# Weighing on VectorE, a later ReLU and sum, and half-size loads of the W pairs

**Profiler page.** How to read it: one execution, slowest core, us unless ns; L and a number is a source line. 1 busy time by engine, 2 the same in 40 slices (tenths; PEclk the granted TensorE clock), 3 DMA queues, 4 the chain that set the end, 5 groups by cost and what they waited for, 6 DMA issues and landing times.

```text
span 1117.1 us, 13719 instructions
## 1 busy us (share of the span) xinstructions
PE 876.7 (78%) x4304; PEld 410.7 (37%) x4304; DVE 819.6 (73%) x1850; ACT 744.9 (67%) x1090; POOL 470.2 (42%) x469
## 2 busy tenths in 40 slices
PE   7878658977797878977789667977789778987565
PEld 3434523432343333433334323433344324443111
DVE  6744379599686897589676996689775997665664
ACT  5434126857588566957578575866668666888796
POOL 3451245325642554425542465425643354434222
PEclk9989678978999889979889999998889989987779
DMA  8644666778767885869747986778857787546563
GB/s 319 250 144 161 254 235 244 269 278 325 278 230 303 309 333 210 302 261 336 299 165 281 368 305 236 292 267 332 300 197 288 291 325 287 189 153 224 208 237 120
DMA packets 49785, 290.64 MB, mean 260 GB/s; under 512 B 5536, under 2 KB 7712, under 8 KB 23072
## 3 DMA queue, kind: packets, MB, share of 16 engines
q1 hardware_dynamic: 49712, 289.76, 69.6%
HBM read 285.54 MB, written 4.19 MB: 259 GB/s over the span
## 4 chain that ended last, share of the span: by engine, by line
issue 30%; PE 21%; DVE 20%; POOL 17%; DMA 7%; ACT 4%; POOLq 0%; SPq 0%; ACTq 0%; DVEq 0%
PE acc L958 7%; POOL weighed L361 7%; DVE k_rows L456 6%; DVE k_rows L465 5%; DMA pair<-adj_pairs 5%; DVE adjt L537 4%; POOL deg_inv L334 3%; PE acc L859 3%; POOL scaled L351 3%; POOL left L394 2%; PE work L914 2%; PE work L1004 2%; POOL left L389 2%; PE work L837 2%; PE work L904 1%
## 5 line engine op out<-in xcount | busy, mean ns | idle before, releaser
L958 PE MATMUL acc<-adjt,weighed 128*64 128x512 f32 x1024 | 298.6, 706 | 109.0 <-POOL weighed L361 109.0
L674 ACT ACTIVATE left<-work 128x512 f32<-128x512 f32 (+3 forms) x288 | 149.1, 523 | 204.8 <-PE work L837 203.9
L361 POOL TENSOR_SCALAR weighed<-hidden,total_sum 128x64 f32<-128x64 f32 x128 | 148.8, 1163 | 321.6 <-DVE total_sum L570 307.3
L741 ACT ACTIVATE adjt<-adjt,edge 128x2048 f32<-128x2048 f32 x128 | 255.6, 1997 | 41.4 <-DVE low_b L539 41.4
L749 ACT ACTIVATE adjt<-adjt,shift 128x2048 f32<-128x2048 f32 x128 | 256.0, 2000 | 4.3
L334 POOL TENSOR_TENSOR deg_inv<-deg,minus_half 128x1 f32<-128x1 f32 x128 | 114.2, 893 | 273.0 <-DVE deg L478 270.9
L859 PE MATMUL acc<-left,scaled 128*64 128x512 f32 (+3 forms) x576 | 168.8, 556 | 33.6 <-POOL scaled L351 33.6
L837 PE MATMUL work<-cst,k_rows 128*128 128x128 f32 x960 | 150.1, 290 | 55.0 <-DVE deg_part L465 48.9
L859 PE MATMUL acc<-k_rows,scaled 128*64 128x512 f32 (+3 forms) x640 | 188.1, 587 | 3.6 <-POOL scaled L351 3.6
L456 DVE TENSOR_TENSOR k_rows<-pair 128x1024 f32<-128x1024 f32 (+1 forms) x192 | 176.9, 944 | 18.6 <-PE work L837 9.7
L465 DVE CUSTOM_DVE_ANT_0 k_rows<-k_rows,gate 128x1024 f32<-128x1024 f32 (+1 forms) x192 | 185.3, 990 | 2.5 <-ACT gate L793 0.3
(11 more groups left out here) (71 smaller groups left out, 723.3 us busy)
## 6 DMA issues: line engine op xcount, KB each, us to landing
adjt<-adj_t SPq DMA_DIRECT2D x128, 1024.0 KB, 5.0
pair<-adj_pairs SPq DMA_DIRECT2D x80, 1024.0 KB, 7.5
pair<-adj_pairs SPq DMA_DIRECT2D x16, 896.0 KB, 6.0
pair<-adj_pairs SPq DMA_DIRECT2D x16, 768.0 KB, 7.0
pair<-adj_pairs SPq DMA_DIRECT2D x16, 640.0 KB, 3.7
pair<-adj_pairs SPq DMA_DIRECT2D x16, 512.0 KB, 3.6
pair<-adj_pairs SPq DMA_DIRECT2D x16, 384.0 KB, 3.6
x_norm<-x_rows SPq DMA_DIRECT2D x8, 512.0 KB, 8.2
```

Source lines behind the costliest of these rows:

```text
L361: nc.gpsimd.tensor_scalar(weighed[j % 2][:, :], hidden[:, j * CH:(j + 1) * CH], total_inv[:, j:j + 1], None, ALU.mult).then_inc(s_hz, 1)
L674: nc.scalar.activation(left[:, at:at + w], bank(k)[:, 0:w], ACT.Identity, accum_out=deg_part[:, 6 * r + 2 + g:6 * r + 3 + g]).then_inc(s_d ...
L741: nc.scalar.activation(a, a, ACT.Prelu, bias=edges_of[b % 2][:, j:j + 1], scale=-1.0, alpha=STEEP).then_inc(s_steep, 1)
L958: m = pe.matmul(chunk_of(acc1, q), weighed[j % 2][:, :], adjt[j % ADJT_SLOTS][:, q * CHUNK:(q + 1) * CHUNK], start=(j == 0), stop=False)
```

**Starting point.**

| | before |
|---|---|
| median of 3 runs | 1109.33 us (1104.61 to 1109.52) |
| the profiled execution's own time, and its span | 1118.89 us, 1117.1 us |
| busy: PE, DVE, ACT, POOL | 876.7, 819.6, 744.9, 470.2 us |
| POOL weighing (L361) | 148.8 us, 128 of 1163 ns |
| DVE sums of W pairs (L456) | 176.9 us, 192 of 944 ns |
| mean granted TensorE clock | 0.901 of full speed |
| DMA | 290.64 MB, mean 260 GB/s |

**Computes.**

```python
# layer 0, h = relu(layernorm(x)), A = sigmoid(U @ U.T) (shared by all batches)
K = 0.5 * (W + W^T) * A ; deg = max(K.sum(-1), 1e-12) ; d = rsqrt(deg)
x = x + w_scale * (d[:, None] * K * d[None, :]) @ h
# layer 1, h = relu(layernorm(x)) @ W1
e  = leaky(h) @ a[:64] (per row) + leaky(h) @ a[64:] (per column)
dj = 0.8 * adj + 0.2 * e
x  = x + relu(softmax(where(dj > 0, dj, -1e12), axis=1) @ h)
```

**Change tried.**

- The weighing goes from POOL to DVE, right behind the clamp and the inverse of the sum, and these three now stand together. In steps 8 to 15 they stand between the sums of W and W^T and the gating of the row; in steps with two rows of layer 0, between the two.
- The ReLU and sum that finish a batch go from its end to step 1 of the next batch, behind that step's logits and shift, and the store goes with them.
- The pairs of W and W^T are loaded and summed in pieces of up to 4 blocks into six slots of half the size (40 pieces per batch instead of 24). Gating stays at up to 8 blocks.

```diff
-PAIR_SLOTS = 3
+PAIR_SLOTS = 6
+LOAD = 4
+LOADS = [(r, c, min(c + LOAD, TILES)) for r in range(TILES) for c in range(r, TILES, LOAD)]
-        pair = [sb(f"pair{i}", 2 * UNIT * P) for i in range(PAIR_SLOTS)]
+        pair = [sb(f"pair{i}", 2 * LOAD * P) for i in range(PAIR_SLOTS)]
 ...
 @block.sync, step
+                    if j == 1 and b > 0:
+                        store(b - 1)
 ...
 @block.gpsimd, step
-                    if j >= 2:
-                        weigh(b, j - 2)
                     for n, r in rows_of(b, j):
                         row(n, r)
 ...
-                weigh(b, TILES - 2)
                 lone(b)
-                weigh(b, TILES - 1)
 ...
 @block.vector
-            def total(b, j):
+            def weigh(b, j):
                 dve.wait_ge(s_e, TILES * b + j + 1)
                 nc.vector.tensor_scalar(total_sum[:, j:j + 1], total_sum[:, j:j + 1], TINY, None,
                                         ALU.max).then_inc(s_z1, 1)
-
-            def invert(b, j):
                 dve.wait_ge(s_z1, TILES * b + j + 1)
                 nc.vector.reciprocal(total_inv[:, j:j + 1], total_sum[:, j:j + 1]).then_inc(s_z, 1)
+                dve.wait_ge(s_z, TILES * b + j + 1)
+                if j == 0:
+                    dve.wait_ge(s_drained, WORK_AT[b, "nodes"] + 2)
+                if j >= 2:
+                    dve.wait_ge(s_mm1, TILES * b + j - 1)
+                nc.vector.tensor_scalar(weighed[j % 2][:, :], hidden[:, j * CH:(j + 1) * CH],
+                                        total_inv[:, j:j + 1], None, ALU.mult).then_inc(s_hz, 1)
 ...
 step
-                    if j >= 2:
-                        invert(b, j - 2)
                     logits(b, j)
                     shifts(b, j)
+                    if j == 1 and b > 0:
+                        finish(b - 1)
 ...
-                    for n, r in rows:
+                    made = MAKE_NEXT_AT.get(j, []) if more else []
+                    for n, r in rows[:1]:
                         if UNIT <= r < TILES:
                             make_row(n, r)
                         if 1 <= r <= TILES:
                             degree(n, r - 1)
 ...
-                    if more:
-                        for r in MAKE_NEXT_AT.get(j, []):
-                            make_row(b + 2, r)
+                    for r in made:
+                        sum_row(b + 2, r)
+                    weigh(b, j - 1)
+                    for r in made:
+                        gate_row(b + 2, r)
+                    for n, r in rows[1:]:
+                        if UNIT <= r < TILES:
+                            make_row(n, r)
+                        if 1 <= r <= TILES:
+                            degree(n, r - 1)
 ...
-                    total(b, j - 1)
-                invert(b, TILES - 2)
                 if l0:
                     logits(b + 1, 0)
-                total(b, TILES - 1)
-                invert(b, TILES - 1)
+                weigh(b, TILES - 1)
                 if l0:
                     shifts(b + 1, 0)
                 if l0:
                     hidden_out(b + 1)
-                finish(b)
+                else:
+                    finish(b)
```

More of the change, by code:

```diff
@@ L41 @@
 UNITS_OF = [[n for n, (row, _, _) in enumerate(UNITS) if row == r] for r in range(TILES)]
-PAIR_SLOTS = 3
+PAIR_SLOTS = 6
+LOAD = 4
+LOADS = [(r, c, min(c + LOAD, TILES)) for r in range(TILES) for c in range(r, TILES, LOAD)]
+LOADS_OF = [[n for n, (row, _, _) in enumerate(LOADS) if row == r] for r in range(TILES)]
 ADJT_SLOTS = 4
-assert len(UNITS) % PAIR_SLOTS == 0 and TILES % ADJT_SLOTS == 0
-PAIR_AT = np.cumsum([0] + [2 * (c1 - c0) * P for _, c0, c1 in UNITS]).tolist()
+assert TILES % ADJT_SLOTS == 0
+PAIR_AT = np.cumsum([0] + [2 * (c1 - c0) * P for _, c0, c1 in LOADS]).tolist()
 PAIR_ROW = PAIR_AT[-1]
@@ L102, with loads_of_rows @@
 MAKE_NEXT_AT = {8: [0], 9: [1], 10: [2], 11: [3], 12: [4], 13: [5], 14: [6], 15: [7]}
-def units_of_rows(rows):
-    return [n for r in rows for n in UNITS_OF[r]]
+def loads_of_rows(rows):
+    return [n for r in rows for n in LOADS_OF[r]]
 J_RESID, J_CENTER, J_HIDDEN, J_COLUMNS, J_STD, J_EDGE, J_NEXT = 8, 9, 10, 11, 11, 13, 11
@@ L246, in load_pair, with load_pairs_behind @@
             def load_pair(b, n):
[L247 to L254, removed]
+                slot = (len(LOADS) * b + n) % PAIR_SLOTS
+                sp.dma_start(pair[slot][:, 0:PAIR_AT[n + 1] - PAIR_AT[n]],
+                             pairs[b, :, PAIR_AT[n]:PAIR_AT[n + 1]]).then_inc(s_pair[slot], 16)
+            def load_pairs_behind(b, loads, last):
+                for n in loads:
+                    if n + PAIR_SLOTS < len(LOADS):
+                        sp.wait_ge(s_sum, len(LOADS) * b + n + 1)
                         load_pair(b, n + PAIR_SLOTS)
                     elif not last:
-                        sp.wait_ge(s_sum, len(UNITS) * b + n + 1)
-                        load_pair(b + 1, n + PAIR_SLOTS - len(UNITS))
+                        sp.wait_ge(s_sum, len(LOADS) * b + n + 1)
+                        load_pair(b + 1, n + PAIR_SLOTS - len(LOADS))
             def load_adjt(b, j):
@@ L287, in step @@
                     if l0:
-                        load_pairs_behind(b + 1, units_of_rows(r for r in ROWS_AT.get(j, []) if UNIT <= r < TILES), not more)
+                        load_pairs_behind(b + 1, loads_of_rows(r for r in ROWS_AT.get(j, []) if UNIT <= r < TILES), not more)
+                    if j == 1 and b > 0:
+                        store(b - 1)
                     if j >= 2:
@@ L291, in step @@
                     if more:
-                        load_pairs_behind(b + 2, units_of_rows(MAKE_NEXT_AT.get(j, [])), False)
+                        load_pairs_behind(b + 2, loads_of_rows(MAKE_NEXT_AT.get(j, [])), False)
                     if j == 4 and l0 and b > 0:
@@ L299, in step, with store @@
                     load_adjt_behind(b, TILES - 1, False)
+            def store(b):
                 sp.wait_ge(s_out, b + 1)
@@ L311, in _ @@
             load_xt(0)
-            load_pairs_behind(0, range(len(UNITS)), False)
-            load_pairs_behind(1, UNITS_OF[0], False)
+            load_pairs_behind(0, range(len(LOADS)), False)
+            load_pairs_behind(1, LOADS_OF[0], False)
             for j in range(ADJT_SLOTS):
@@ L316, in _ @@
             load_xt(1)
-            load_pairs_behind(1, units_of_rows([1, 2]), False)
+            load_pairs_behind(1, loads_of_rows([1, 2]), False)
             load_x(2)
-            load_pairs_behind(1, units_of_rows(range(3, UNIT)), False)
+            load_pairs_behind(1, loads_of_rows(range(3, UNIT)), False)
             for b in range(BATCH - 2):
@@ L323, in _ @@
             step(BATCH - 1, False, False)
+            store(BATCH - 1)
             sp.wait_ge(s_stored, 16 * BATCH)
@@ L352, in scale_row @@
                                         deg_inv[:, r:r + 1], 0.0, ALU.mult, ALU.max).then_inc(s_scaled, 1)
[L354 to L358, removed]
-                if j >= 2:
-                    pool.wait_ge(s_mm1, TILES * b + j - 1)
-                nc.gpsimd.tensor_scalar(weighed[j % 2][:, :], hidden[:, j * CH:(j + 1) * CH],
-                                        total_inv[:, j:j + 1], None, ALU.mult).then_inc(s_hz, 1)
             def center(n):
@@ L439, in _, with sum_row @@
         def _(dve):
[L440 to L444, removed]
+            def sum_row(b, r):
+                for n in LOADS_OF[r]:
+                    _, c0, c1 = LOADS[n]
+                    if r == UNIT and c0 == r:
                         dve.wait_ge(s_filled, turned_by(b, UNIT - 1))
-                    if r >= UNIT:
+                    if r >= UNIT and c0 == r:
                         dve.wait_ge(s_mm0, TILES * b + r - UNIT + 1)
@@ L452, in make_row, with gate_row @@
                         dve.wait_ge(s_mm0, TILES * b)
-                    dve.wait_ge(s_pair[n % PAIR_SLOTS], 16 * (len(UNITS) // PAIR_SLOTS * b + n // PAIR_SLOTS + 1))
+                    g = len(LOADS) * b + n
+                    dve.wait_ge(s_pair[g % PAIR_SLOTS], 16 * (g // PAIR_SLOTS + 1))
                     at, w = K_AT[r] + (c0 - r) * P, (c1 - c0) * P
-                    p = pair[n % PAIR_SLOTS]
+                    p = pair[g % PAIR_SLOTS]
                     nc.vector.tensor_tensor(k_rows[:, at:at + w], p[:, 0:w], p[:, w:2 * w], ALU.add).then_inc(s_sum, 1)
+            def gate_row(b, r):
                 for n in UNITS_OF[r]:
                     _, c0, c1 = UNITS[n]
-                    dve.wait_ge(s_sum, len(UNITS) * b + n + 1)
+                    made = [m for m in LOADS_OF[r] if LOADS[m][2] <= c1]
+                    dve.wait_ge(s_sum, len(LOADS) * b + made[-1] + 1)
                     if b == 0:
@@ L467, in make_row @@
                                                    deg_part[:, col:col + 1]).then_inc(s_k, 1)
+            def make_row(b, r):
+                sum_row(b, r)
+                gate_row(b, r)
             def degree(b, r):
```

(2 more changed lines are left out.)

**Outcome.** Faster: a run takes 3.8% less time than it did.

The changed kernel takes 1064.24 us (median of 4 runs, 1062.92 to 1065.5); the kernel before took 1106.97 us beside it (1100.88 to 1109.52). The ratio is 0.9622, 95% interval 0.9576 to 0.9667: about 43 us are gone.

A forecast was written before the change was run, and what follows sets the result against it. VectorE was taken to set the pace in steps 8 to 15, TensorE to be fullest in steps 1 to 7. Per batch -3 - 4 + 3 = -4 us, about 28 over seven boundaries: 1081, stated as 1083 us, range 1058 to 1110.

The forecast's parts named there:

- -3 us in steps 1 to 7: Steps 1 to 7 of a batch: TensorE has only 8 us idle per batch and gets 3 of them back.
- -4 at the batch's end: Batch's end: VectorE's waits of 3.73 us (last weighing) and 2.38 us (last product) go; 4 of the 6 us counted.
- +3 in steps 8 to 15: Steps 8 to 15: VectorE, the limit there, gets 1.6 us of added sums and 1.6 us of weighings per batch.
- The change takes that link from GpSimd's queue: TensorE's layer-1 product waits 109.0 us in all for GpSimd's weighing, which also holds up the scaling of layer-0 rows.
- The way to the other side: VectorE's busiest steps: three small operations each wait 1 us more, 56 us lost, about 1137 us; slower by over 0.5%: 0.15.

**Why the prediction was right, and for the wrong reason.**

The forecast was 1083 us, 26 us less than 1109; measured were 1064 us, 43 us less than the kernel before beside it (1107). The direction and the range held, the main reason given did not. The forecast was a sum of three terms per batch: -3 us in steps 1 to 7, -4 at the batch's end, +3 in steps 8 to 15. From the logits of one tile to those of another (the first work of each step on VectorE), the traces show -1.7, -6.1 and +0.2 us in their place. A gain and a cost that were both put too high cancelled in the sum; that is luck.

**The main cause is the order of VectorE's instructions, not the engine of the weighing.** With the new order alone (clamp and inverse ahead of the gating or of the second row, the ReLU and sum in the next batch), weighing still on GpSimd and loads still whole, the kernel took 1063.8 us, 0.9587 of before. With the weighing on VectorE alone, in the old order, it took 1110.0 us, 1.001 of before (interval 0.997 to 1.005), though at a lower granted clock (0.898 on average, against 0.916 in the runs of the kernel before beside it). Once the order is new the engine is worth little: with the weighing put back alone the changed kernel took 2.4 us more, no clear difference, and with whole loads 6.5 us more (1063.8 against 1057.3).

**"The change takes that link from GpSimd's queue": the step that failed.** The prediction put TensorE's 109 us of waiting for weighed rows down to GpSimd's queue, and gave 3 us per batch for it in steps 1 to 7. But a shorter wait did not make a shorter time: with the weighing on VectorE in the old place the wait fell to 71.6 us and the time stayed; with the weighing put back on GpSimd in the new order it rose from 38 to 60 us, and the time hardly moved. Part of the wait was never GpSimd's: the clamp and the inverse that release the weighing stood behind a whole row's gating in VectorE's queue, and with the new order alone the wait was 64.6 us with the weighing still on GpSimd. The gain in steps 1 to 7 was small: from the logits of tile 1 to those of tile 8 it was 1.7 us, and part of that is a lower clock in two of the five batches before (0.91); the one batch that ran at full clock took 47.6 us, against 47.3 after, where the ReLU and sum (1.2 us) now lie among these steps. The Trainium skill, "GPSIMD Engine Reference", section "Performance versus the Vector engine", has a float32 add of 2048 columns 1.96 times as slow on GpSimd as on VectorE; the traces agree in direction (1163 against 317 ns for a weighing), and little of the time hung on it.

**The batch's end was named rightly and sized too small.** The prediction counted 4 of the 6 us that VectorE idled there, 3.73 us for the last weighing and 2.38 us for the last product. From the logits of tile 15 to those of tile 1 of the next batch the time fell from 20.5 to 14.4 us, by 6.1. This too is the order: with the order alone the end took 15.2 us, with the weighing on VectorE alone 20.9, since VectorE then waited for TensorE instead (2.09 and 2.91 us at one end). TensorE's chain shortened as well: with clamp, inverse and weighing put back behind the gating, TensorE stood still 2.63 us for the weighing of tile 14, came later to the next batch's hidden rows, and VectorE waited 1.65 us for these; the changed kernel has neither wait. With the ReLU and sum put back alone the kernel took 1087.7 us, 23.5 us more; with the three operations put back to the step's end alone 1089.2 us, 25 us more.

**The cost on VectorE in steps 8 to 15 was set against a wrong limit.** The prediction added 3 us per batch, since VectorE with 56.6 of 64 us seemed to set the pace there. The work grew by more than that, from 63.1 to 67.3 us in one batch with its end: a weighing took 0.32 us where 0.2 were estimated, and each sum more 0.17 us where at most 0.13 were counted (197.4 us for 320, against 175.6 for 192). The time did not follow: from the logits of tile 8 to those of tile 15 it was 58.3 us before and 58.5 after, and with the batch's end the half became shorter (465.7 to 455.1 us over seven batches). VectorE had been idle for a tenth of that half, in waits, among them those at the batch's end and 9.5 us in all for ScalarE's drained blocks in step 10, which are gone with the new order (the wait in step 10 also with the weighing on VectorE alone, where the time stayed). That the added work went into such waits is argued, not shown. The half pieces cost 7 us in all (with whole pieces the kernel took 1057.3 us), where 1.6 us per batch had been counted. The Trainium skill, "Perfetto Trace Analysis", section "Optimizing Scalar/DVE Operations", says that each instruction carries an overhead of its own and that larger ones can help a saturated engine; the traces agree, with these 197.4 and 175.6 us.

**The way to the other side did not come.** It was feared that the small operations in the middle of the step would wait for the exponentials. VectorE's wait ahead of the clamp fell instead, from 90.2 to 70.3 us.

**What each part is worth depends on the others.** One after the other: the two moves at the batch's end (the ReLU and sum in the next batch, clamp and inverse early in the last step alone) gave 23.6 us on the kernel before; the early place in the other steps brought the time down by 20.6 us more, the weighing on VectorE by 6.5, and the half pieces took 7 back. Undone one at a time in the changed kernel they are worth 23.5 (ReLU and sum), 25.0 (place), 2.4 (engine) and -7.0 us (pieces). But the two moves at the batch's end, undone there together, cost 34.8 us and not 23.6: the same moves are worth more in the kernel that has the early place in the other steps as well. Why is argued, not shown: what one wait frees, the next one in the queue takes.

**What to carry to other kernels.**

On engines that work in program order, ask first where an instruction that releases another engine stands in its queue, and only then on which engine it runs: two instructions of some 0.15 us (clamp and inverse), moved ahead of one row's gating or of a second row, and the ReLU and sum of a product moved into the next batch were worth the whole 4%, with the weighing still on its old engine. The total of a wait on an engine is no price: moving the weighing alone took 37 us from TensorE's wait without a change in time. And test bundled changes apart: this one carried a part that cost 7 us.

**What the runs showed of the hardware.**

A small VectorE instruction is sometimes held until a GpSimd instruction ends. The changed kernel's timeline at the end of a batch shows it twice (start us, us), and five of its batch ends have instructions of these two lengths:
```profile
642.38 1.98 POOL L374 TENSOR_TENSOR x_norm<-x_norm,ln_var 128x1024 f32<-128x1024 f32 x1
...
642.90 1.51 DVE L578 TENSOR_SCALAR weighed<-hidden,total_sum 128x64 f32<-128x64 f32 x1
...
644.32 2.98 POOL L388 TENSOR_TENSOR left<-hidden,flag 128x1024 f32<-128x1024 f32 x1
...
645.48 1.98 DVE L465 CUSTOM_DVE_ANT_0 k_rows<-k_rows,gate 128x128 f32<-128x128 f32 x1
```
The weighing, 0.25 us as a rule, lasted 1.51 us and ended at 644.41, when GpSimd's instruction ended (644.36); the gating of 128 columns, 0.29 us elsewhere in this trace, lasted 1.98 us and ended at 647.46, beside GpSimd's 647.30. With the weighing put back on GpSimd, GpSimd's instruction began behind this gating at the same batch's end (646.88 against 646.39), and all 16 gatings of 128 columns took 0.28 or 0.29 us. The Trainium skill, "SBUF — State Buffer", section "Who interferes with whom", tells of a pair of ports that the two engines share and that one of them holds for a whole instruction; the ends of these instructions agree with that. So the weighing on VectorE is not always the quick one: where GpSimd works on 1024 columns it took longer than the 1.16 us that GpSimd took for one on average.
